# One core, an attention and feed-forward block: the order of loads and constants ahead of the chunk loop

## The chip, the cores and the metric

The kernel runs on one core of a Trainium2 chip. The metric is the device time of one execution in microseconds (us), less is better. The core's engines run separate instruction streams: TensorE (PE, with weight loads shown as PEld), VectorE (DVE), ScalarE (ACT), GpSimd (POOL) and SyncE (SP). DMAs are issued by SP, ACT or POOL and move data on 16 DMA engines that all queues share.

## The reference

`x` is 16 x 256 tokens of 128 features, 4096 tokens in all. Two layers follow each other, each with a norm before and after and a residual:

```
x = x + layernorm(attn(layernorm(x)))
x = x + layernorm(ffn(layernorm(x)))

attn(x):  normed = layernorm(x) * ln_g + ln_b
          v, gate = split(silu(normed @ W_h + b_h));  qk = silu(normed @ W_qk + b_qk)
          quad_q, lin_q, quad_k, lin_k = qk * os_gamma[h] + os_beta[h]
          # in groups of 32 tokens; rel_pos_bias[i, j] = rel_emb[bucket(i, j)] * sqrt(128)
          attn = relu(quad_q @ quad_k.T / 32 + rel_pos_bias) ** 2
          out = attn @ v + lin_q @ (lin_k.T @ v) / n       # n = 256 tokens of a row
          return (gate * out) @ W_out + b_out + x
ffn(x):   h = silu(x @ w1.T * s1) * (x @ w2.T * s2)        # 128 -> 512
          h = gelu(h @ h1.T * sh1);  h = gelu(h @ h2.T * sh2)
          return h @ w3.T * s3                              # 512 -> 128
```

## The kernel before

The tokens are worked in eight chunks of 512 (four tiles of 128 tokens). A loop runs over chunks 1 to 6; step i does the feed-forward part of chunk i-1, the output projection of chunk i and the attention of chunk i+1. The last chunk is done after the loop in two halves. What the change touches lies ahead of the loop: there the constants are loaded, the attention of chunks 0 and 1 is done, and the weights are prepared. Every engine's stream is written out by hand, and semaphores are the only order between them; an instruction that waits holds up all that stand behind it on its engine.

The streams ahead of the loop, with the lines of the kernel before:

- SP issues, in this order: chunk 0 of `x` (`x_res`, L276), chunk 1 of `x` (`x_in1`, L284; the profile calls it `x_in`), the vectors (`vec`, L285), the attention weights (`att`, L286), the identity (`ident`, L287), the output weights (the second part of `att`, L288), the feed-forward weights (`ffn`, six pieces, L290, 2.75 MB) and chunk 2 of `x` (L270).
- ACT issues the one-hot table and `rel_emb` (L665, L666), and the two broadcast biases (L670, L671).
- PE first runs `WARM_UP` products whose results nobody reads (L475), then the product that looks up the relative bias (L483), bias products of the raw attention weights (L489, L494), the transposes of chunk 0 (L312), two more products that nobody reads, and the projections qk, gate and v (L321 to L346, L332 to L334), similarities (L352), linear scores (L361, L365) and the mix (L379).
- Projections and feed-forward products work in pairs of a rounded operand ("hi") and its remainder ("lo"). The attention weights are scaled by `ln_g` on DVE (L916, written into `gelu_t`), rounded on ACT (L680, L686), and their remainders made on DVE (L923, L938). For `x_hat` the same is done by ACT L624 (`xt_hi`) and DVE L795 (`xt_lo`).
- The relative bias: ACT scales the looked-up row (`rel_row`, L675, one partition of 1024 numbers, 32 x 32). POOL then issues four DMAs (L1118) that write it into the four diagonal blocks of `rel_bias` (128 x 128, elsewhere -1e38), and DVE waits for all four before `bias_similarities(0)` (L808).
- The rounded feed-forward weights `ffn_hi` come from DRAM again, by six DMAs of POOL that convert (L1122). PE waits for all six ahead of the loop. ACT sums the low halves of the plain `ffn` pieces (L636), to choose between two versions of the loop.

`WARM_UP` is 5. The norm of a tile is `bn_stats`, `bn_aggr` (DVE), and `rsqrt` in two steps on POOL (L1053 or L1056, L1061). On POOL the order is: root of chunk 0, the four bias DMAs, root of chunk 1 (`root_x(1)`), the six converting DMAs, `add_b_out(0)` (L1076).

Of the kernel before, what the change touches and what calls it, by code (L numbers as in the profile page):

```python
# [28 lines left out]
P = 128  # L29
# [5 lines left out]
GROUP = 32  # L35
CHUNK = 512
CHUNKS = TOKENS // CHUNK
TILES = CHUNK // P
# [6 lines left out]
WARM_UP, WAIT_SPLIT, WAIT_WEIGHTS = 5, 2, 4  # L45
# [22 lines left out]
F32 = mybir.dt.float32  # L68
# [9 lines left out]
def build(nc, x, att_w, ffn_w, vectors, bias_v, b_out, rel_emb, one_hot, identity, out):  # L78
    ctx = ExitStack()
    with ctx:  # L80
        def sb(name, shape, dt=F32):
            return ctx.enter_context(nc.sbuf_tensor(name, shape, dt))

        def sem(name):
            return ctx.enter_context(nc.semaphore(name))
# [12 lines left out]
        rel_row = sb("rel_row", [1, GROUP * GROUP])  # L98
        rel_bias = sb("rel_bias", [P, P])
# [96 lines left out]
        rel_ps, rel_row_set, rel_bias_in, gqk_set = (  # L196
            sem("rel_ps"), sem("rel_row_set"), sem("rel_bias_in"), sem("gqk_set"))
# [32 lines left out]
        def col(c, n=1):  # L230
            return vec[:, c:c + n]
# [32 lines left out]
        def _(sp):  # L264
# [19 lines left out]
            sp.dma_start(x_in1[:, :, :], x_chunks[1]).then_inc(x1_loaded, 16)  # L284
            sp.dma_start(vec[:, :], vectors).then_inc(vec_in, 16)  # L285
            sp.dma_start(att[:, 0:WOUT], att_w[:, 0:WOUT]).then_inc(att_in, 16)  # L286
            sp.dma_start(ident[:, :], identity).then_inc(ident_in, 16)  # L287
            sp.dma_start(att[:, WOUT:ATT_COLS], att_w[:, WOUT:ATT_COLS]).then_inc(out_w_in, 16)  # L288
            for p, (a, b) in enumerate(FFN_PIECES):
                sp.dma_start(ffn[:, a:b], ffn_w[:, a:b]).then_inc(ffn_in[p], 16)  # L290
# [454 lines left out]
        def _(dve):  # L745
# [34 lines left out]
            def x_normalize_twice(i):  # L780
                name, n, source = x_norm_of(i)
                dve.wait_ge(rstd_done[name], n + 1)
                normalize(name, x_hat, of(source), x_hat_set, root=TILES)
# [113 lines left out]
            def z_normalize(f, b=B_TOK, tiles=range(TILES)):  # L897
# [12 lines left out]
                              ALU.subtract).then_inc(b_less_g_set, 1)  # L910
            dve.wait_ge(x1_loaded, 16)
# [3 lines left out]
            dve.wait_ge(att_in, 16)  # L915
            dve.tensor_scalar(att_g, att[:, 0:WOUT], col(C_LNG), None, ALU.mult).then_inc(att_scaled, 1)  # L916
            x_normalize_twice(0)
            dve.wait_ge(bn_done["x"], 1)
            for t in range(TILES):
                last = dve.bn_aggr(mv["x"][:, t, :], bn["x"][:, t, :])  # L920
            last.then_inc(mv_done["x"], 1)
            dve.wait_ge(att_rounded, 1)
            dve.tensor_tensor(att_lo[:, WG:WOUT], att_g[:, WG:WOUT], att_hi[:, WG:WOUT].bitcast(F32),  # L923
                              ALU.subtract).then_inc(att_split, 1)
# [10 lines left out]
                                     ALU.mult, ALU.add).then_inc(att_scaled, 1)  # L935
            quadratic_heads(0)
# [3 lines left out]
            dve.wait_ge(rel_bias_in, 16 * (P // GROUP))  # L940
# [101 lines left out]
        def _(pool):  # L1042
# [21 lines left out]
            def root_x(i):  # L1064
                name, n, source = x_norm_of(i)
                if follows_another(i):
                    root(name, n, twice=True)
                else:

                    root(name, 0, once=False, twice=True)  # L1070
# [43 lines left out]

            pool.wait_ge(rel_row_set, 2)
            for g in range(P // GROUP):
                s = slice(g * GROUP, (g + 1) * GROUP)
                pool.dma_start(rel_bias[s, s], rel_row[:, :].rearrange("p (k q) -> p k q", q=GROUP)  # L1118
                               ).then_inc(rel_bias_in, 16)
            root_x(1)  # L1120
            for p, (a, b) in enumerate(FFN_PIECES):
                pool.dma_start(ffn_hi[:, a:b], ffn_w[:, a:b]).then_inc(ffn_hi_in[p], 16)  # L1122
            pool.wait_ge(bout_in, 16)
            add_b_out(0)
# [94 lines left out]
```

## Time and profile before

| | |
|---|---|
| median of 3 runs | 300.65 us (299.87 to 301.42) |
| the profiled execution's own time | 300.79 us |
| its span, first to last instruction | 299.0 us |
| mean granted TensorE clock | 0.989 |
| PE busy | 281.3 us (94%) |
| DVE busy | 232.5 us (78%) |
| ACT busy | 177.7 us (59%) |
| POOL busy | 121.0 us (40%) |
| the loop's first product (L406) starts at | 40.07 us |

The span is counted from the first instruction that the profile shows; some 1.8 us of the execution's time lie around it. Busy shares are means over the whole span, most of which is the loop; the stretch ahead of the loop is the first 40 us. Times in the rows are us from the span's start. A row of the timeline has the start, the busy time of the group, the engine and line, what is written and read, the count, and in brackets how long the engine was idle before it and what ended that.

### The profile page before, as it was taken

The page shows a single profiled execution, that of the slowest core. Times are in us where ns is not written, and L with a number is a line of the kernel's source. Part 1 is how long each engine was busy: PE and PEld are TensorE (multiplying, and loading weights), DVE is VectorE, ACT ScalarE, POOL GpSimd, SP SyncE. Part 2 cuts the span into 40 slices and gives each one's busy share as a digit, 9 for nine tenths or more (in the row PEclk, how much of TensorE's full clock was granted, in tenths as well). Part 3 has the DMA queues.
Part 4 walks back from the last instruction along what each step waited for, and adds up shares of the span by engine and source line. Part 5 has one row for each costly group of instructions (what it writes and reads, how often), then busy time and mean ns, then how long its engine had stood idle before and what let it go on. Part 6 is the DMA issues. An engine that isn't in the chain of part 4 may idle for free.

```text
span 299.0 us, 4923 instructions
## 1 busy us (share of the span) xinstructions
PE 281.3 (94%) x1529; PEld 236.1 (79%) x1529; DVE 232.5 (78%) x671; ACT 177.7 (59%) x291; POOL 121.0 (40%) x164
## 2 busy tenths in 40 slices
PE   6599899999999999999999999999999999999990
PEld 2488677888888888888888888888888888778990
DVE  3576899868898689968888689968888678758754
ACT  2289444594565834595556734595556744686980
POOL 4561362325813463225723364235723334213702
PEclk9899999999999999999999999999999999999997
DMA  5994100010201020010201020010200020000011
GB/s 144 398 292 164 35 0 3 1 35 1 70 0 35 0 72 0 0 35 0 70 0 35 0 68 2 0 35 0 70 0 0 0 69 1 0 2 0 5 33 41
DMA packets 14988, 12.84 MB, mean 43 GB/s; under 512 B 992, under 2 KB 13280, under 8 KB 14976
## 3 DMA queue, kind: packets, MB, share of 16 engines
q1 hardware_dynamic: 13600, 9.45, 10.0%
q0 software_dynamic: 992, 2.90, 2.9%
q10 hardware_dynamic: 384, 0.33, 0.5%
q8 instruction: 7, 0.11, 0.2%
q14 instruction: 5, 0.04, 0.0%
HBM read 10.57 MB, written 2.10 MB: 42 GB/s over the span
## 4 chain that ended last, share of the span: by engine, by line
PE 75%; ACT 10%; DVE 6%; DMA 2%; POOL 2%; issue 2%; SPq 0%; DVEq 0%; POOLq 0%
PE bank L406 24%; PE bank L407 23%; PE bank L379 8%; PE bank L389 4%; PE bank L361 3%; ACT L599 3%; DMA att<-in_att_w 2%; PE bank L352 2%; PE bank L365 2%; ACT gelu_t L655 2%; PE bank L469 1%; ACT z_t L663 1%; ACT qk_t L599 1%; ACT h_hi L657 1%; PE bank L312 1%
## 5 line engine op out<-in xcount | busy, mean ns | idle before, releaser
L655 ACT ACTIVATE gelu_t<-bank,vec 128x512 f32<-128x512 f32 (+1 forms) x72 | 47.2, 655 | 52.1 <-PE bank L407 51.6
L406 PE MATMUL bank<-h_hi,ffn_hi 128*128 128x512 f32 (+1 forms) x180 | 66.3, 377 | 0.5 <-DVE h_lo L876 0.5
L407 PE MATMUL bank<-h_lo,ffn_hi 128*128 128x512 f32 (+1 forms) x180 | 64.9, 369 | 0.0
L407 PE MATMUL bank<-g_lo,ffn_hi 128*128 128x512 f32 (+1 forms) x144 | 51.9, 370 | 0.0
L406 PE MATMUL bank<-g_hi,ffn_hi 128*128 128x512 f32 (+1 forms) x144 | 51.9, 370 | 0.0
L647 ACT ACTIVATE silu_h<-bank,vec 128x512 f32<-128x512 f32 (+1 forms) x36 | 23.0, 642 | 29.0 <-PE bank L407 28.9
L406 PEld LDWEIGHTS bank<-h_hi,ffn_hi 128*128 128x128 f32 x180 | 33.9, 188 | 7.2 <-POOL h_hi L1091 0.9
L407 PEld LDWEIGHTS bank<-h_lo,ffn_hi 128*128 128x128 f32 x180 | 33.9, 188 | 4.9
L890 DVE TENSOR_TENSOR h_lo<-gelu_t,h_hi 128x512 fp32r<-128x512 f32 (+1 forms) x36 | 26.7, 759 | 12.9 <-ACT h_hi L657 12.7
L1091 POOL TENSOR_SCALAR h_hi<-silu_h 128x512 fp32r<-128x512 f32 (+1 forms) x36 | 26.1, 727 | 22.7 <-DVE silu_h L870 22.1
L406 PEld LDWEIGHTS bank<-g_hi,ffn_hi 128*128 128x128 f32 x144 | 27.1, 188 | 5.1 <-issue 0.3
L407 PEld LDWEIGHTS bank<-g_lo,ffn_hi 128*128 128x128 f32 x144 | 27.1, 188 | 5.0
L379 PE MATMUL bank<-weights,v_tok 128*128 128x256 f32 x128 | 29.4, 380 | 0.1
L406 PE MATMUL bank<-x1t_hi,ffn_hi 128*128 128x512 f32 (+1 forms) x72 | 28.0, 395 | 1.0 <-DVE silu_h L870 0.5
L870 DVE SCALAR_TENSOR_TENSOR silu_h<-bank,vec,silu_h 128x512 f32<-128x512 f32 (+1 forms) x36 | 24.5, 686 | 5.1 <-ACT silu_h L647 5.1
L876 DVE TENSOR_TENSOR h_lo<-silu_h,h_hi 128x512 fp32r<-128x512 f32 (+1 forms) x36 | 23.1, 643 | 5.0 <-POOL h_hi L1091 5.0
L407 PE MATMUL bank<-x1t_lo,ffn_hi 128*128 128x512 f32 (+1 forms) x72 | 26.2, 369 | 0.0
L890 DVE TENSOR_TENSOR g_lo<-gelu_t,g_hi 128x512 fp32r<-128x512 f32 (+1 forms) x36 | 23.4, 663 | 3.6 <-ACT g_hi L657 3.5
L379 PEld LDWEIGHTS bank<-weights,v_tok 128*128 128x128 f32 x128 | 23.6, 190 | 3.1 <-issue 0.2
L1083 POOL TENSOR_SCALAR head_t<-qk_t,vec 128x512 f32<-128x512 f32 x12 | 12.4, 1038 | 32.6 <-ACT qk_t L599 32.6
L657 ACT ACTIVATE g_hi<-bank,vec 128x512 fp32r<-128x512 f32 (+1 forms) x36 | 23.7, 658 | 0.0
L657 ACT ACTIVATE h_hi<-bank,vec 128x512 fp32r<-128x512 f32 (+1 forms) x36 | 23.4, 651 | 0.0
(123 smaller groups left out, 548.8 us busy)
## 6 DMA issues: line engine op xcount, KB each, us to landing
ffn<-in_ffn_w SPq DMA_DIRECT2D x5, 512.0 KB, 8.7
ffn_hi<-in_ffn_w POOLq DMA_DIRECT2D x5, 512.0 KB, 5.6
x_res<-in_x SPq DMA_DIRECT2D x8, 256.0 KB, 2.9
x_in<-in_x SPq DMA_DIRECT2D x7, 256.0 KB, 2.8
out_x<-y_out SPq DMA_DIRECT2D x7, 256.0 KB, 2.2
att<-in_att_w SPq DMA_DIRECT2D x1, 320.0 KB, 7.4
ffn<-in_ffn_w SPq DMA_DIRECT2D x1, 256.0 KB, 9.2
ffn_hi<-in_ffn_w POOLq DMA_DIRECT2D x1, 256.0 KB, 7.2
```

What stands on the lines that cost most here:

```text
L379: last = pe.matmul(bank[B_GATE[k]][:, r * ROW:(r + 1) * ROW], v_tok[:, 2 * r + t, k * P:(k + 1) * P], weights[:, r, 2 * t:2 * t + 2, :].re ...
L389: last = pe.matmul(bank[B_TOK][:, cols(t)], gated_t[:, k, cols(t)], att[:, WOUT + k * DIM:WOUT + (k + 1) * DIM], start=(k == 0), stop=(k = ...
L406: pe.matmul(ps, ffn_hi[:, w], hi, start=start, stop=False)
L407: return pe.matmul(ps, ffn_hi[:, w], lo, start=False, stop=stop)
L647: act.activation(silu_t[:, m, s], bank[b0 + 2 * m % 4][:, s], ACT.Silu, scale=col(C_S1 + m)).then_inc(silu_set, 1)
L655: act.activation(gelu_t[:, m, s], bank[b0 + m][:, s], ACT.Gelu, scale=col(scale + m))
L657: act.activation(hi[:, m, s], bank[b0 + m][:, s], ACT.Gelu, scale=col(scale + m)).then_inc(hi_set, 1)
L870: dve.scalar_tensor_tensor(h0[:, m, s], bank[b0 + 2 * m % 4 + 1][:, s], col(C_S2 + m), silu_t[:, m, s], ALU.mult, ALU.mult).then_inc(h0_se ...
L876: dve.tensor_tensor(h0_lo[:, m, s], h0[:, m, s], h0_hi[:, m, s].bitcast(F32), ALU.subtract).then_inc(h0_lo_set, 1)
L890: dve.tensor_tensor(lo[:, m, s], gelu_t[:, m, s], hi[:, m, s].bitcast(F32), ALU.subtract).then_inc(lo_set, 1)
L1083: last = pool.tensor_scalar(head_t[:, h, :], qk_t[:, :], col(C_GAMMA + h), col(C_BETA + h), ALU.mult, ALU.add)
L1091: pool.tensor_scalar(h0_hi[:, m, s], h0[:, m, s], 1.0, 0.0, ALU.mult, ALU.add).then_inc(h0_hi_set, 1)
```

## The change

`WARM_UP` goes from 5 to 7. On SP, `x_in1` is issued behind `vec`, `att` and `ident`. Behind the output weights SP waits for the finished `rel_row` and issues one DMA from it into a block of 32 x 32 (`rel_block`); the six `ffn` pieces and chunk 2 of `x` follow behind that. DVE copies the block four times into the diagonal of `rel_bias`, and the four DMAs of POOL are gone. On DVE the `bn_stats` of chunk 1 move from ahead of the weights' scaling to behind the first remainder `att_lo`, and their `bn_aggr` behind the last scaling of the v weights. On POOL `add_b_out(0)` moves ahead of the six converting DMAs, and these wait for the last plain `ffn` piece.

```diff
-WARM_UP, WAIT_SPLIT, WAIT_WEIGHTS = 5, 2, 4
+WARM_UP, WAIT_SPLIT, WAIT_WEIGHTS = 7, 2, 4
...
+        rel_block = sb("rel_block", [GROUP, GROUP])
...
             load_residual(0)
-            sp.dma_start(x_in1[:, :, :], x_chunks[1]).then_inc(x1_loaded, 16)
             sp.dma_start(vec[:, :], vectors).then_inc(vec_in, 16)
             sp.dma_start(att[:, 0:WOUT], att_w[:, 0:WOUT]).then_inc(att_in, 16)
             sp.dma_start(ident[:, :], identity).then_inc(ident_in, 16)
+            sp.dma_start(x_in1[:, :, :], x_chunks[1]).then_inc(x1_loaded, 16)
             sp.dma_start(att[:, WOUT:ATT_COLS], att_w[:, WOUT:ATT_COLS]).then_inc(out_w_in, 16)
+
+            sp.wait_ge(rel_row_set, 2)
+            sp.dma_start(rel_block[:, :], rel_row[:, :].rearrange("p (k q) -> p k q", q=GROUP)
+                         ).then_inc(rel_block_in, 16)
             for p, (a, b) in enumerate(FFN_PIECES):
                 sp.dma_start(ffn[:, a:b], ffn_w[:, a:b]).then_inc(ffn_in[p], 16)
...
                               ALU.subtract).then_inc(b_less_g_set, 1)
+            dve.wait_ge(att_in, 16)
+            dve.tensor_scalar(att_g, att[:, 0:WOUT], col(C_LNG), None, ALU.mult).then_inc(att_scaled, 1)
+            x_normalize_twice(0)
+            dve.wait_ge(att_rounded, 1)
+            dve.tensor_tensor(att_lo[:, WG:WOUT], att_g[:, WG:WOUT], att_hi[:, WG:WOUT].bitcast(F32),
+                              ALU.subtract).then_inc(att_split, 1)
             dve.wait_ge(x1_loaded, 16)
             for t in range(TILES):
                 last = dve.bn_stats(bn["x"][:, t, :], x_in1[:, t, :])
             last.then_inc(bn_done["x"], 1)
-            dve.wait_ge(att_in, 16)
-            dve.tensor_scalar(att_g, att[:, 0:WOUT], col(C_LNG), None, ALU.mult).then_inc(att_scaled, 1)
-            x_normalize_twice(0)
-            dve.wait_ge(bn_done["x"], 1)
-            for t in range(TILES):
-                last = dve.bn_aggr(mv["x"][:, t, :], bn["x"][:, t, :])
-            last.then_inc(mv_done["x"], 1)
-            dve.wait_ge(att_rounded, 1)
-            dve.tensor_tensor(att_lo[:, WG:WOUT], att_g[:, WG:WOUT], att_hi[:, WG:WOUT].bitcast(F32),
-                              ALU.subtract).then_inc(att_split, 1)
             low_x_hat(0)
...
+            dve.wait_ge(bn_done["x"], 1)
+            for t in range(TILES):
+                last = dve.bn_aggr(mv["x"][:, t, :], bn["x"][:, t, :])
+            last.then_inc(mv_done["x"], 1)
             quadratic_heads(0)
...
-            dve.wait_ge(rel_bias_in, 16 * (P // GROUP))
+
+            dve.wait_ge(rel_block_in, 16)
+            for g in range(P // GROUP):
+                s = slice(g * GROUP, (g + 1) * GROUP)
+                last = dve.tensor_copy(rel_bias[s, s], rel_block[:, :])
+            last.then_inc(rel_bias_set, 1)
+            dve.wait_ge(rel_bias_set, 1)
             bias_similarities(0)
...
             root("x0", 1)
-
-            pool.wait_ge(rel_row_set, 2)
-            for g in range(P // GROUP):
-                s = slice(g * GROUP, (g + 1) * GROUP)
-                pool.dma_start(rel_bias[s, s], rel_row[:, :].rearrange("p (k q) -> p k q", q=GROUP)
-                               ).then_inc(rel_bias_in, 16)
             root_x(1)
+            pool.wait_ge(bout_in, 16)
+            add_b_out(0)
+            pool.wait_ge(ffn_in[-1], 16)
             for p, (a, b) in enumerate(FFN_PIECES):
                 pool.dma_start(ffn_hi[:, a:b], ffn_w[:, a:b]).then_inc(ffn_hi_in[p], 16)
-            pool.wait_ge(bout_in, 16)
-            add_b_out(0)
```

## Rows read from the trace of the kernel before

**Rows 1.** Chain of waits in order of time, 0 to 27 us: start, length, what.

```profile
2.40 7.36 DMA att<-in_att_w
10.34 1.04 DVE x_hat L759 x4
...
13.50 0.43 PE bank L321
...
16.46 0.24 PE bank L346
16.70 1.13 PE bank L352 x8
```

**Rows 2.** Timeline of SP's DMA issues, 0 to 27 us.

```profile
1.30 0.50 SPq L284 DMA_DIRECT2D x_in<-in_x  x1
...
3.83 5.02 SPq L290 DMA_DIRECT2D ffn<-in_ffn_w  x6
```

**Rows 3.** The tile `x_in` up to 8 us: its DMA's time from issue to landing.

```profile
DMA to landing us min/median/max: 3.9/3.9/3.9
```

**Rows 4.** Timeline of DVE, 0 to 27 us.

```profile
4.50 0.87 DVE L748 BATCH_NORM_STATS2 bn_x<-x_res 128x6 f32<-128x128 f32 x4 [2.93 <-DMA x_res<-in_x]
...
11.57 0.52 DVE L923 TENSOR_TENSOR att_lo<-gelu_t,att_hi 128x384 fp32r<-128x384 f32 x1
12.89 0.69 DVE L795 SCALAR_TENSOR_TENSOR xt_lo<-bank,xt_hi 128x512 fp32r<-128x512 f32 x1 [0.80 <-ACT xt_hi L624]
13.50 0.15 DVE L927 TENSOR_TENSOR bias_gqk<-bank,vec 128x3 f32<-128x3 f32 x1
...
15.61 1.00 DVE L801 TENSOR_SCALAR head_t<-qk_t,vec 128x512 f32<-128x512 f32 x2 [1.17 <-ACT qk_t L599]
...
18.36 0.69 DVE L808 SCALAR_TENSOR_TENSOR sim_b<-bank,rel_bias 128x512 f32<-128x512 f32 x1 [1.42 <-DMA rel_bias<-rel_row]
...
23.11 0.69 DVE L831 TENSOR_TENSOR gated_t<-bank,gate_t 128x512 f32<-128x512 f32 x1 [0.42 <-PE bank L379]
```

**Rows 5.** Windows: busy of PE, PEld, DVE, ACT, POOL; clock; DMA share; GB/s.

```profile
4.00:5.00 1.00, 0.35 (x2) 0.11 (x2) 0.50 (x3) 0.00 (x0) 0.00 (x0) 1.00 1.12 339
5.00:6.00 1.00, 1.00 (x3) 0.09 (x2) 0.75 (x6) 0.00 (x0) 0.00 (x0) 1.00 0.44 80
...
13.00:14.00 1.00, 1.00 (x4) 0.81 (x3) 0.98 (x3) 0.00 (x0) 0.92 (x3) 0.50 1.04 426
```

**Rows 6.** Timeline of PE, 0 to 27 us, and around 40 us.

```profile
1.62 2.50 PE L475 MATMUL bank<-h_hi 128*128 128x512 f32 x5 [1.62 <-DVE rel_bias L905]
4.78 2.23 PE L483 MATMUL bank<-hot,rel 128*1 128x512 f32 x4 [0.65 <-DMA rel<-in_rel_emb]
9.80 0.83 PE L489 MATMUL bank<-b_less_g,att 128*128 128x1 f32 x6 [2.79 <-DMA att<-in_att_w]
...
40.07 0.47 PE L406 MATMUL bank<-x1t_hi,ffn_hi 128*128 128x512 f32 x1
```

**Rows 7.** Timeline of POOL, 0 to 36 us.

```profile
6.65 1.02 POOL L1061 TENSOR_TENSOR rstd_x<-arg_x,minus_half 128x4 f32<-128x4 f32 x1
...
16.21 3.30 POOL L1122 DMA_DIRECT2D ffn_hi<-in_ffn_w  x6
22.85 1.28 POOL L1076 TENSOR_TENSOR x_norm_b<-x_norm,bout 128x512 f32<-128x512 f32 x1 [3.33 <-DVE x_norm L759]
...
30.49 0.19 POOL L1053 TENSOR_SCALAR arg_att<-mv_att 128x4 f32<-128x4 f32 x1 [6.36 <-DVE mv_att L753]
```

**Rows 8.** Timeline of ACT, 0 to 27 us.

```profile
10.79 0.58 ACT L675 ACTIVATE rel_row<-bank 1x512 f32<-1x512 f32 x1
...
21.57 1.05 ACT L636 ACTIVATE silu_h<-ffn 128x1024 bf16<-128x1024 uint16 x1
```

**Rows 9.** DMA issues: queue, count, KB each, median us from issue to landing.

```profile
ffn<-in_ffn_w SPq DMA_DIRECT2D x5, 512.0 KB, 8.7
ffn_hi<-in_ffn_w POOLq DMA_DIRECT2D x5, 512.0 KB, 5.6
...
out_x<-y_out SPq DMA_DIRECT2D x2, 128.0 KB, 2.3
...
rel_bias<-rel_row POOLq DMA_DIRECT2D x4, 4.0 KB, 4.5
```

More of the change, by code:

```diff
@@ L195, in build @@
         b_less_g_set, bias_ps, bias_added = sem("b_less_g_set"), sem("bias_ps"), sem("bias_added")
-        rel_ps, rel_row_set, rel_bias_in, gqk_set = (
-            sem("rel_ps"), sem("rel_row_set"), sem("rel_bias_in"), sem("gqk_set"))
+        rel_ps, rel_row_set, rel_block_in, rel_bias_set, gqk_set = (
+            sem("rel_ps"), sem("rel_row_set"), sem("rel_block_in"), sem("rel_bias_set"), sem("gqk_set"))
         ffn_hi_in = [sem(f"ffn_hi_in{p}") for p in range(len(FFN_PIECES))]
```

## The prediction

> **What bounds the kernel now.** I read four views in this order. The page's busy shares first: TensorE is busy for 94% of the span, so the loop is bound by it, and nothing of the loop is edited. The edit lies ahead of the loop, in the first 40.07 us, and what it saves or costs there moves the loop and the end by the same amount. Next the chain of waits of this stretch: its longest piece is the transfer of the attention weights, issued at 2.40 and landed at 9.76. Behind it come DVE's scaling and `x_hat`, then TensorE without a gap into the qk and gate products, similarities and mix [rows 1]. So the head is a chain that starts when `att` lands. TensorE sat idle 2.79 us for it [rows 6].
>
> Then the DMA queue, for why `att` lands so late. Chunk 0 of `x` was there at 4.50 [rows 4]. Chunk 1, issued at 1.30 and ahead of `att`, took 3.9 us to 5.2 [rows 2, 3]. Only 320 KB and the small vectors then lie between 5.2 and 9.76. At the 339 GB/s of the slice before, 320 KB would be about 1 us, but between 5 and 6 us the DMA engines moved 80 GB/s at a share of 0.44 [rows 5]. So the 4.6 us hold a hole whose cause the profile doesn't show.
>
> Last the waits of DVE: `bias_similarities` waited 1.42 us for the four bias DMAs [rows 4]. That looks like a second loss, but 4 us later DVE waits for TensorE's mix again, 0.42 us [rows 4], so it had caught up: TensorE, not DVE, carried the chain meanwhile.
>
> **The change part by part, against the profiled execution's 300.79 us (0.14 above the median).**
>
> *`x_in1` behind `att`.* This takes one transfer of 256 KB and one issue slot from in front of `att`. Three estimates of its worth: the slot alone is 0.55 us (1.30 to 1.85, where the next issue begins); the distance of the two landings is 5.2 - 4.5 = 0.7; 256 KB (262 thousand bytes) at 339 GB/s is 0.77 [rows 2 to 5]. The upper bound is that the hole goes too: then `x_hat` is held only by the root of chunk 0, ready at 7.67 [rows 7], against its start at 10.34, and 2.7 us are gained. The lower bound is zero: the queue order decides nothing if a late DMA engine does. I take 0.8, near the two estimates that agree, since I have no reason for the hole to close. `att` would land at about 8.96.
>
> *`x_in1` itself* is issued at about 2.8. With its own 3.9 us it lands at 6.7, with the 8.7 of a big load in the same stretch [rows 9] at 11.5. DVE asks for it after `att_lo`: that ended at 12.09, 2.3 us behind `att`, with a `bn_aggr` in between that moves away, so at about 11.2 or a little sooner. The statistics (0.87) fit into the 0.80 that DVE waits for `xt_hi` [rows 4]. The `bn_aggr` goes in front of the heads, where DVE waited 1.17. Chunk 1's root on POOL comes later, for an `x_hat` needed only after 20 us, and no longer stands behind four DMA issues. Cost 0; what lateness would cost is a rival.
>
> *Two more warm-up products.* Five took 2.50 us from 1.62, and the lookup begins at 4.78 after 0.65 us of idle time [rows 6]. Two more at 0.43 (the spacing of the half-clock products [rows 1]) are 0.86, so up to 0.2 late on a row that ACT scales long before it is needed. Cost 0.
>
> *The relative bias.* ACT finishes the row at 11.37 [rows 8], so at 10.6. One DMA of 4 KB takes between the 2.3 us of the lightly loaded stores and the 4.5 of the four it replaces [rows 9]: landed between 12.9 and 15.5 with its issue. Four copies of 32 x 32 cost between 0.15 each (the 128 x 3 add) and 0.52 (128 x 384) [rows 4]; nearer the small one, 0.6 in all, at most 2.1. DVE was free 1.42 us before `sim_b`, at 16.94, now 16.1, with the similarities not done before about 17. So the copies fill a wait, and `sim_b` gains perhaps 0.5. The gain ends at DVE's 0.42 us wait for TensorE: 0 on the chain. If the copies cost the full 2.1, DVE is 0.4 to 0.7 later than its shifted schedule, which that 0.42 mostly absorbs: at most 0.3.
>
> *The feed-forward loads behind SP's wait.* They start at about 11.05 instead of 3.83. 2.75 MB (2.88 million bytes) at 426 GB/s [rows 5] are 6.8 us, and 2 us of latency (the 2.3 of a 128 KB store less its 0.3 of data) bring the first piece by 14.3 and the last by 19.9. The upper bound is the old 8.7 per piece: first by 20.2. ACT first asks at 21.57 [rows 8], now 20.8, and for one more piece a microsecond later. Chunk 2 of `x` rides behind them and is read in the loop. Cost 0. What it costs when the cover is gone: `round_x_hat(1)` stands behind two of those sums on ACT, and TensorE behind it. The Trainium skill, "DMA: Bandwidth & Descriptors", section "Rules for kernel authors", speaks against this edit: a DMA should be issued early and waited for late, so that its fixed cost is overlapped. By that rule alone the 7.2 us of lost head start would stand in the sum, and make it 307.05; by the rows all of it is covered.
>
> *The converting loads behind `add_b_out(0)`.* That ended at 24.13 and the six issues took 3.30 [rows 7], so they now run from 23.3 to 26.6; median landing 5.6 [rows 9] gives 32, and 10 us after the first issue would still be 33.3. TensorE needs them at about 39.3. POOL's next work waited 6.36 us for DVE until 30.49 [rows 7], so the issues hide there. Cost 0, with 6 us to spare.
>
> *Sum:* 300.65 - 0.8 = 299.85 for the median.
>
> **The rivals.**
>
> *The clock stays up (1).* Between 13 and 14 us the granted clock is 0.50, the lower of its two levels, 1.2 GHz [rows 5]: TensorE had been idle for `att` until 9.80, then did six one-column products and transposes. In that state a 512-column product takes 0.43 of the chain, at full clock 0.24 [rows 1]. With earlier weights and more work before them it may not fall. Then the third qk product follows `xt_lo` (done 13.58 [rows 4]) and ends near 14.0 instead of 14.8; DVE's heads and with them the similarities start 0.7 sooner. On top of 0.8: 299.15. For it: the idle gap shrinks by 0.8. Against: the gap stays 2 us, and in the forecast the lower clock only meets the gate products instead of qk, which gives nothing back.
>
> *The hole closes (2).* `att` lands by 7.5 or so and the gain is 2 to 2.7: about 298.3, down to 297.3 with the clock as well. For it: the engines were more than half idle. Against: nothing in the rows ties that to `x_in1`.
>
> *Nothing moves (3).* `att` lands when the hole ends, whatever stands ahead of it: 300.65.
>
> *Slower (4): `x_in1` late on DVE.* Place: the wait in front of the statistics, with `xt_lo`, the bias and the heads behind it, and TensorE's third qk product behind `xt_lo`. That product began at 14.36 in the chain, 0.8 us after `xt_lo` was done, so lateness L past 11.2 costs about L - 0.7. At L = 1.5 (landing at 12.7) the gain is gone; from a landing at 14.2 on, 11.4 us after issue, the kernel is slower by over 0.5%, about 302.2. The big loads' 8.7 doesn't reach this; but the move puts it right behind the hole.
>
> *Slower (5): the feed-forward weights late.* By the rows it decides only if the second piece lands after about 21.9 and must reach 24.2 to cost 0.5%, some 13 us after the wait ends: 302.2 again. The rows give it little. It is what the Trainium skill's rule on issuing early, named above, speaks for.
>
> **How the numbers follow.** Forecast 0.42, clock 0.26, hole closed 0.15, nothing 0.08, late `x_in1` 0.07, late weights 0.02. The predicted time is the forecast's, 299.8. Half a per cent, 1.5 us, is about what a measurement can tell from no change: below 299.15 is faster, above 302.15 slower. The clock case sits on that edge (0.15 of its 0.26), the closed hole is nearly all below (0.14), and 0.07 of the forecast: faster 0.36. Slower: the larger part of the two late cases, 0.06. The rest, 0.58, is no difference. The range from 298.0 to 300.8 leaves out the deepest part of the closed hole (0.07) and most of the late cases and spread above (0.10).
>
> **What would show it.** Right: DVE's scaling starts near 8.96 and the loop's first product near 39.3; `sim_b` no longer waits for a DMA; ACT's sums and TensorE's entry to the loop wait for no load. The clock rival shows as a granted clock of 1.00 between 12 and 16 us; the closed hole as a scaling before 8.2. Wrong: `att` landing at 9.8 again, or DVE idle in front of chunk 1's statistics.

## Result: 5 us, from two places that the prediction priced too low or not at all

| | before | after |
|---|---|---|
| median | 301.01 us (299.87 to 301.42) | 295.94 us (295.59 to 296.17) |
| the profiled execution, its span | 300.79, 299.0 us | 295.82, 294.0 us |
| DVE's scaling of `att` starts (L916, now L917) | 9.79 us | 7.17 us |
| similarities start (L352, now L357) | 16.70 us | 13.57 us |
| the loop's first product (L406, now L411) | 40.07 us | 36.99 us |
| from there to the end of the span | 258.9 us | 257.0 us |

The ratio is 0.9833 [0.9814, 0.9853]: faster by 5 us, outside the range of 298.0 to 300.8. Of the 5.0 us of span, 3.1 are gained before the similarities (the products of the quadratic heads) start, and are kept up to the loop. The other 1.9 arise inside the loop, whose code is the same.

The chain of waits after, which answers to [rows 1]:

```profile
0.81 3.77 DMA x_res<-in_x
...
6.66 1.11 POOL rstd_x L1072
...
7.79 1.13 DVE x_hat L764 x4
...
10.58 0.38 PE bank L326
10.96 0.24 PE bank L329
11.20 0.50 PE bank L331
...
13.57 1.16 PE bank L357 x8
```

`att` is no longer in it. `x_hat` now waits for the root of chunk 0 on POOL, which begins with the load of `x` itself. The qk products are no longer 0.43 apart, and the gate products behind them start every 0.23 us (11.53, 11.76, below), the spacing that went with a granted clock of 1.00 before [rows 1]: TensorE ran them at 2.4 GHz.

SP's issues, DVE and PE after, which answer to [rows 2], [rows 4] and [rows 6], one timeline in each fence:

```profile
1.85 0.43 SPq L286 DMA_DIRECT2D att<-in_att_w  x1
...
2.80 0.43 SPq L288 DMA_DIRECT2D x_in<-in_x  x1
...
8.78 0.61 SPq L292 DMA_DIRECT2D rel_block<-rel_row  x1
9.43 3.26 SPq L295 DMA_DIRECT2D ffn<-in_ffn_w  x6
```

```profile
7.17 0.55 DVE L917 TENSOR_SCALAR gelu_t<-att,vec 128x640 f32<-128x640 f32 x1 [0.98 <-DMA att<-in_att_w]
...
9.30 0.86 DVE L924 BATCH_NORM_STATS2 bn_x<-x_in 128x6 f32<-128x128 f32 x4
10.44 0.69 DVE L800 SCALAR_TENSOR_TENSOR xt_lo<-bank,xt_hi 128x512 fp32r<-128x512 f32 x1 [0.28 <-ACT xt_hi L629]
...
13.78 0.72 DVE L949 COPY rel_bias<-rel_block 32x32 f32<-32x32 f32 x4
14.84 0.69 DVE L813 SCALAR_TENSOR_TENSOR sim_b<-bank,rel_bias 128x512 f32<-128x512 f32 x1 [0.34 <-PE bank L357]
```

```profile
1.62 3.35 PE L480 MATMUL bank<-h_hi 128*128 128x512 f32 x7 [1.62 <-DVE rel_bias L910]
4.94 2.12 PE L488 MATMUL bank<-hot,rel 128*1 128x512 f32 x4
7.18 0.83 PE L494 MATMUL bank<-b_less_g,att 128*128 128x1 f32 x6
...
11.53 0.39 PE L349 MATMUL bank<-xt_hi,att_hi 128*128 128x512 f32 x1
11.76 0.40 PE L350 MATMUL bank<-xt_lo,att_hi 128*128 128x512 f32 x1
```

The statistics of chunk 1 wait for nothing, the copies take 0.72 us together, and `sim_b` waits 0.34 us, for TensorE and no longer for a DMA. Between `att`'s issue and landing there are 5.3 us instead of 7.36. One more window of before, which [rows 5] leaves out, and then the windows after (busy of PE, PEld, DVE, ACT, POOL; clock; DMA share; GB/s):

```profile
6.00:7.00 1.00, 1.00 (x3) 0.08 (x1) 0.78 (x4) 0.59 (x1) 0.65 (x2) 1.00 0.55 154
```

```profile
5.00:6.00 1.00, 1.00 (x2) 0.11 (x2) 0.85 (x8) 0.00 (x0) 0.00 (x0) 1.00 0.73 227
6.00:7.00 1.00, 1.00 (x3) 0.08 (x1) 0.18 (x2) 0.59 (x1) 0.54 (x2) 1.00 0.93 253
```

227 GB/s where there were 80, and 253 where there were 154. Whether the change closes the hole or gets `att` past it is taken up behind e13. POOL and ACT after, against [rows 7] and [rows 8]:

```profile
19.51 1.28 POOL L1087 TENSOR_TENSOR x_norm_b<-x_norm,bout 128x512 f32<-128x512 f32 x1 [4.50 <-DVE x_norm L764]
20.73 3.44 POOL L1130 DMA_DIRECT2D ffn_hi<-in_ffn_w  x6
27.40 0.19 POOL L1064 TENSOR_SCALAR arg_att<-mv_att 128x4 f32<-128x4 f32 x1 [3.23 <-DVE mv_att L758]
```

```profile
18.48 1.05 ACT L641 ACTIVATE silu_h<-ffn 128x1024 bf16<-128x1024 uint16 x1
```

The converting issues hide in POOL's wait as forecast, and ACT's first sum of a plain `ffn` piece waits for no load although SP began to issue them only at 9.43.

For the loop, its period, read from two table loads of ACT (one line, one step apart), before and then after:

```profile
113.47 1.28 ACT L655 ACT_TABLE_LOAD   x1
...
147.30 1.28 ACT L655 ACT_TABLE_LOAD   x1
```

```profile
109.81 1.28 ACT L660 ACT_TABLE_LOAD   x1
...
143.35 1.28 ACT L660 ACT_TABLE_LOAD   x1
```

33.83 us a step before, 33.54 after: 0.29 us, six times, is 1.7 of the 1.9. In the page's list of groups the feed-forward products on `g_hi` and `g_lo` went from a mean of 370 ns each to 367 and 366, those on `h` from 377 and 369 to 376 and 368. Something made the products themselves shorter.

### The profile page after: what moved, and what is told of

Its sections match the earlier page's. It is cut to its first block, busy times and chain, and to the rows that moved or that the text cites. A ratio compares the mean times of both kernels' runs of the same rounds, so it can differ in the third digit from the quotient of the medians.

```text
span 294.0 us, 4928 instructions
## 1 busy us (share of the span) xinstructions
PE 279.0 (95%) x1531; PEld 235.0 (80%) x1531; DVE 234.5 (80%) x675; ACT 177.5 (60%) x291; POOL 119.4 (41%) x160
## 3 DMA queue, kind: packets, MB, share of 16 engines
q1 hardware_dynamic: 13648, 9.46, 10.5%
## 4 chain that ended last, share of the span: by engine, by line
PE 77%; ACT 11%; DVE 6%; issue 2%; POOL 2%; DMA 1%; POOLq 0%; DVEq 0%; ACTq 0%; SPq 0%
PE bank L411 23%; PE bank L412 23%; PE bank L384 9%; PE bank L394 4%; PE bank L366 3%; ACT L604 3%; PE bank L357 3%; PE bank L370 2%; ACT gelu_t L660 2%; ACT qk_t L604 2%; PE bank L474 2%; ACT h_hi L662 1%; ACT z_t L668 1%; DMA x_res<-in_x 1%; PE bank L402 1%
## 5 line engine op out<-in xcount | busy, mean ns | idle before, releaser
L411 PE MATMUL bank<-h_hi,ffn_hi 128*128 128x512 f32 (+1 forms) x180 | 66.1, 376 | 0.5 <-DVE h_lo L881 0.5
L411 PE MATMUL bank<-g_hi,ffn_hi 128*128 128x512 f32 (+1 forms) x144 | 51.5, 367 | 0.0
L412 PE MATMUL bank<-g_lo,ffn_hi 128*128 128x512 f32 (+1 forms) x144 | 51.3, 366 | 0.0
L411 PEld LDWEIGHTS bank<-h_hi,ffn_hi 128*128 128x128 f32 x180 | 34.0, 189 | 7.3 <-issue 1.3
L895 DVE TENSOR_TENSOR h_lo<-gelu_t,h_hi 128x512 fp32r<-128x512 f32 (+1 forms) x36 | 27.5, 782 | 10.7 <-ACT h_hi L662 10.6
L411 PEld LDWEIGHTS bank<-g_hi,ffn_hi 128*128 128x128 f32 x144 | 27.2, 189 | 4.7 <-issue 0.4
L411 PE MATMUL bank<-x1t_hi,ffn_hi 128*128 128x512 f32 (+1 forms) x72 | 27.9, 393 | 1.0 <-DVE silu_h L875 0.5
```

The lines of the kernel that those rows point to most:

```text
L411: pe.matmul(ps, ffn_hi[:, w], hi, start=start, stop=False)
L412: return pe.matmul(ps, ffn_hi[:, w], lo, start=False, stop=stop)
L895: dve.tensor_tensor(lo[:, m, s], gelu_t[:, m, s], hi[:, m, s].bitcast(F32), ALU.subtract).then_inc(lo_set, 1)
```

## The experiments

Medians in us; each group of runs had the kernel before beside it, and the ratio is to that. The columns on `att`, loop and step are read from one profiled execution each.

| run | kernel | median | ratio [95%] | `att` scaled at | loop starts | step |
|---|---|---|---|---|---|---|
| e1 | before, order of SP and DVE only | 297.97 | 0.9909 [0.9873, 0.9946] | 7.94 | 37.58 | |
| e2 | before, `ffn` held back only | 299.55 | 0.9949 [0.9926, 0.9972] | 8.39 | 39.02 | |
| e3 | before, 128 unused bytes | 299.42 | 0.9935 [0.9911, 0.9958] | 9.42 | 40.09 | 33.54 |
| e4 | after, `rel_block` last | 297.73 | 0.9889 [0.9865, 0.9913] | 7.00 | 36.82 | 33.80 |
| e5, e18 | after, `WARM_UP` 5 | 297.76, 296.40 | 0.9873 [0.9846, 0.9900], 0.9856 [0.9827, 0.9884] | 7.16, 8.01 | 38.90, 39.10 | |
| e6 | after, bias by four POOL DMAs | 296.28 | 0.9843 [0.9822, 0.9864] | 6.84 | 37.35 | |
| e7 | after, converting loads early | 295.99 | 0.9828 [0.9807, 0.9848] | 7.26 | 37.09 | |
| e8 | before, 128 bytes ahead of all | 300.89 | 0.9990 [0.9971, 1.0009] | 9.46 | 40.14 | 33.80 |
| e9 | after, 128 more bytes | 297.85 | 0.9908 [0.9888, 0.9927] | 7.13 | 36.97 | 33.80 |
| e10 | after, 512 more bytes | 295.89 | 0.9849 [0.9822, 0.9876] | 7.12 | 36.95 | 33.53 |
| e11 | before, `WARM_UP` 7 | 300.94 | 1.0001 [0.9985, 1.0017] | 9.34 | 40.13 | |
| e12 | before, `bout` late | 298.10 | 0.9906 [0.9884, 0.9928] | 7.20 | 38.84 | |
| e13 | after, `bout` late | 296.10 | 0.9830 [0.9807, 0.9853] | 7.09 | 36.93 | |
| e14 | before, three small edits | 296.33 | 0.9847 [0.9823, 0.9872] | 7.13 | 37.33 | |
| e15 | before, `bout` from many rows | 299.30 | 0.9917 [0.9885, 0.9950] | 7.46 | 39.26 | |
| e16 | before, `bias_raw` late | 301.70 | 1.0025 [1.0004, 1.0046] | 6.77 | 42.46 | |
| e17 | e14 with `WARM_UP` 5 | 296.89 | 0.9877 [0.9846, 0.9909] | 7.34 | 37.67 | |

### Order or hold (e1, e2)

The theory was that taking `x_in1` from in front of `att` closes the hole; the rival, that it is the loads queued behind `att`, which the change holds back.

```diff
             load_residual(0)
-            sp.dma_start(x_in1[:, :, :], x_chunks[1]).then_inc(x1_loaded, 16)
...
             sp.dma_start(ident[:, :], identity).then_inc(ident_in, 16)
+            sp.dma_start(x_in1[:, :, :], x_chunks[1]).then_inc(x1_loaded, 16)
```

(and DVE's `bn_stats` and `bn_aggr` of chunk 1 behind the scaling, as in the change)

> The kernel before, with only chunk 1 of x moved behind the identity on SP, and DVE's order to match; the feed-forward loads still follow at once. Theory A (the transfer ahead of the attention weights held them up, hole included): the weights land near 7.1 us instead of 9.8, the loop starts near 37, and the time falls by about 3 us (head alone). Theory B (the hole comes from the feed-forward loads that are issued right behind): the weights come 0.5 to 0.8 earlier and no more, the hole stays between 5 and 7.5, and the time falls by 0.8.

```diff
+            sp.wait_ge(rel_row_set, 2)
             for p, (a, b) in enumerate(FFN_PIECES):
                 sp.dma_start(ffn[:, a:b], ffn_w[:, a:b]).then_inc(ffn_in[p], 16)
```

> The kernel before, with only a wait on SP for the finished relative-bias row ahead of the six feed-forward loads; chunk 1 of x stays in front of the attention weights. Theory A: the weights still land near 9.8 and the time does not move, or rises a little. Theory B: the weights land between 7 and 8, and the time falls by 2 to 2.5 us.

Neither alone. The order brought the scaling from 9.79 to 7.94, holding back to 8.39, both together to 7.17. In time, by the ratios, the order alone is worth 2.7 us (1.6 to 3.8) and the hold alone 1.5; the whole change without its effect on the loop (e4, below) is worth 3.3. So the order carries most of the head's gain, and the two overlap. The windows of e1:

```profile
5.00:6.00 1.00, 1.00 (x2) 0.13 (x1) 0.81 (x7) 0.00 (x0) 0.00 (x0) 1.00 0.54 153
6.00:7.00 1.00, 1.00 (x2) 0.13 (x1) 0.00 (x0) 0.44 (x1) 0.76 (x2) 1.00 0.49 127
```

The hole stayed, and `att` only met less of it. So both theories name a cure and not the cause. e1 also shows the bias: with the head 2 us earlier, `sim_b` waits 1.88 us for the four DMAs, and now on the chain.

### Placement (e3, e4, e8, e9, e10)

`rel_block` takes 128 bytes of each partition, and all buffers allocated behind it move by as much: the operands of the loop's products (`x1t`, `h`, `g`), but not the weights `ffn_hi`, allocated ahead. The theory was that this shift makes the loop's products shorter, the rival that the loop gains from what the change does to the head.

```diff
+        unused_block = sb("unused_block", [GROUP, GROUP])
         rel_bias = sb("rel_bias", [P, P])
```

> The kernel before, with an unused buffer of 32 x 32 where the changed kernel has its block, so that every later buffer lies 128 bytes further on, and nothing else. Theory C (the loop's 512-column products are 5 ns closer together in the changed kernel because their operands lie elsewhere): the head is as before, a loop step takes 33.5 us instead of 33.8, and the time falls by about 2 us. Theory D (the loop's gain belongs to the execution, not to the program): no change.

```diff
-        rel_block = sb("rel_block", [GROUP, GROUP])
...
         rstd = {n: sb(f"rstd_{n}", [P, 2 * TILES]) for n in NORMS}
+        rel_block = sb("rel_block", [GROUP, GROUP])
```

> The changed kernel, with the block of 32 x 32 allocated behind all other buffers, so that these lie where they did before. Theory C: the loop step is 33.8 us again, the head stays as in the changed kernel, and 2 of the 5 us are lost: about 298. Theory D: as the changed kernel, 296.

Both say placement. A block that nobody uses gives the kernel before the short step and 1.7 us (301.1 to 299.42), its head unchanged; the change with the block at the end has the early loop start and the long step, and loses 1.8. What matters about the place was open: the operands' own address, or how far they lie from the weights.

```diff
+        unused_block = sb("unused_block", [GROUP, GROUP])
         att = sb("att", [P, ATT_COLS])
```

> The kernel before with the unused 128 bytes ahead of all buffers, so that weights and operands move together. If the spacing of the 512-column products depends on where the moving operand lies by itself, the gain of 1.7 us comes as in the run with the gap behind the weights: about 299.4. If it depends on the distance between the weights and the moving operand, nothing is gained: 301.

e8 moved weights and operands together: no gain, though its operands lie where those of e3 do, and e3 gained with its weights where they were before. So it is neither address by itself, but how the two lie to each other. Added up from the sizes of the buffers in between, each rounded up to 32 bytes (an assumption; no trace shows addresses), the distance from `ffn_hi` to `h0_hi` is 384 bytes over a multiple of 512 before, and 0 over it after.

```diff
         rel_block = sb("rel_block", [GROUP, GROUP])
+        unused_block = sb("unused_block", [GROUP, 32])
         rel_bias = sb("rel_bias", [P, P])
```

(32 columns in e9, 128 in e10)

> The changed kernel with an unused block of 128 bytes a partition between rel_block and rel_bias: the loop's operands lie 256 bytes further from the weights than before the change, the distance being 128 over a multiple of 512 (384 over before the change, 0 after it). If the products are quick only where that distance is a multiple of 512: the loop step is 33.8 us again and the time is 297.7, as with the block allocated last. If the kernel before merely had an unlucky distance, and any other does: 33.54 and 295.9.

> The changed kernel with an unused block of 512 bytes a partition there: the distance is again a multiple of 512. If that is the rule: step 33.54 us, time 295.9, no difference from the changed kernel. If the gain belongs to the one address or to the small gap: 33.8 and 297.7.

The page's group of the products on `g_lo` in e9 and then in e10 (count; busy us, mean ns):

```profile
L413 PE MATMUL bank<-g_lo,ffn_hi 128*128 128x512 f32 (+1 forms) x144 | 51.8, 370 | 0.0
```

```profile
L413 PE MATMUL bank<-g_lo,ffn_hi 128*128 128x512 f32 (+1 forms) x144 | 51.3, 366 | 0.0
```

128 bytes over a multiple is as long as 384 over it, and with 512 more bytes it is short again, 295.89 against 295.94 after. Of the distances tried (0, 128 and 384 over a multiple of 512) only the multiple is short, and 512 more bytes change nothing; 256 over it was not tried, and why it is so isn't shown. Every buffer behind the block moved with the operands, so that it is these two buffers and no other pair is the likeliest reading, since the products themselves got shorter, but it wasn't isolated.

### The other parts of the change (e5, e6, e7, e11, e17, e18)

```diff
-WARM_UP, WAIT_SPLIT, WAIT_WEIGHTS = 7, 2, 4
+WARM_UP, WAIT_SPLIT, WAIT_WEIGHTS = 5, 2, 4
```

> The changed kernel with five warm-up products instead of seven. If the two more products are what keeps TensorE's clock up through the projections of chunk 0, the qk products fall back to the 0.43 us spacing in at least some executions, and the time rises by 0.3 to 0.7 us. If the earlier attention weights alone do that, the time stays at 296 (less than 0.3 us apart).

> The changed kernel with WARM_UP 5 a second time, with more executions, since its times lay in two groups (295.9 to 296.5 and 297.6 to 298.1). If the two products are worth 1.8 us: most executions near 297.8 again. If they lay so by chance: half and half, median 296.9, so that the products are worth about 1.

The reverse edit on the kernel before:

> The kernel before with WARM_UP 7 and nothing else. If the two products are worth something by themselves: TensorE's rate rises before the qk products, which are then 0.23 apart and not 0.43, and the time is 300.0 to 300.3 (the 0.7 of the first rival). If they only count together with weights that land early, since the idle time ahead of the bias products stays about 2.7 us: 300.9, no difference. att lands at 9.8 in either case.

On the kernel before the two products are worth nothing: 300.94. In the changed kernel they decide a toss. With five of them the times fall into two groups some 1.8 us apart: of the 12 executions of e5 and e18, six lie between 295.85 and 296.45 and six between 297.64 and 298.3, so that the two medians (297.76, 296.40) are chance; the mean of the 12, 297.07, is 1.2 above that of the changed kernel (295.91), by the ratios about 0.9. With seven, all 21 executions of the changed kernel, e6, e7, e10 and e13 lie below 297.0. The profile of e18 shows the late case, TensorE's timeline:

```profile
4.91 3.57 PE L488 MATMUL bank<-hot,rel 128*1 128x512 f32 x4 [0.79 <-DMA rel<-in_rel_emb]
...
12.33 0.63 PE L326 MATMUL bank<-xt_hi,att_hi 128*128 128x512 f32 x1
12.75 0.63 PE L329 MATMUL bank<-xt_hi,att_lo 128*128 128x512 f32 x1
13.18 0.63 PE L331 MATMUL bank<-xt_lo,att_hi 128*128 128x512 f32 x1
13.61 0.46 PE L349 MATMUL bank<-xt_hi,att_hi 128*128 128x512 f32 x1
```

The lookup took 3.57 us, 2.12 in the changed kernel, and the qk products are 0.42 apart up to 13.6: TensorE was still at the spacing of 1.2 GHz, after five products and an idle 0.79. (`att` landed 0.85 later in this execution than in that of e5, where it was as early as after; the loop started nearly as late in both, 38.90 and 39.10.) The seven products of the change ran into the lookup without a gap. The column of the granted clock doesn't show this (it reads 1.00 in these microseconds of e18); the spacing of the products does. Neither e5 nor e18 has a profile of the early case; e17, with five products too (296.86), has one:

```profile
5.20 3.57 PE L484 MATMUL bank<-hot,rel 128*1 128x512 f32 x4 [1.07 <-DMA rel<-in_rel_emb]
...
12.19 0.39 PE L345 MATMUL bank<-xt_hi,att_hi 128*128 128x512 f32 x1
12.42 0.39 PE L346 MATMUL bank<-xt_lo,att_hi 128*128 128x512 f32 x1
```

The lookup took 3.57 us there as well, but the gate products are 0.23 apart and the loop starts at 37.67. So by these profiles the two groups differ in whether the rate rose ahead of the projections or among them, and not in the lookup.

```diff
+            pool.wait_ge(rel_row_set, 2)
+            for g in range(P // GROUP):
+                s = slice(g * GROUP, (g + 1) * GROUP)
+                pool.dma_start(rel_bias[s, s], rel_row[:, :].rearrange("p (k q) -> p k q", q=GROUP)
+                               ).then_inc(rel_block_in, 16)
             root_x(1)
```

(in the changed kernel, without the load into `rel_block` and the copies; the block itself stays allocated)

> The changed kernel with the relative bias written by four POOL DMAs as before, and no block and no copies; the feed-forward loads still wait for the row. If the bias was worth nothing on the chain even in the faster head (as forecast), 296. If the head is now so early that the four transfers end behind the similarities and hold up the mix, sim_b waits for a DMA again and the time rises by 0.3 to 1.5 us.

```profile
16.17 0.69 DVE L811 SCALAR_TENSOR_TENSOR sim_b<-bank,rel_bias 128x512 f32<-128x512 f32 x1 [2.39 <-DMA rel_bias<-rel_row]
```

`sim_b` waits 2.39 us for the four DMAs, and the loop starts 0.36 us later (37.35 against 36.99). The time is 0.3 more, which the intervals of the two ratios alone would not tell apart. So nearly all of the wait is caught up, as the prediction had it of the 1.42 before, and a rest is left now that the head is shorter.

```diff
+            for p, (a, b) in enumerate(FFN_PIECES):
+                pool.dma_start(ffn_hi[:, a:b], ffn_w[:, a:b]).then_inc(ffn_hi_in[p], 16)
             pool.wait_ge(bout_in, 16)
             add_b_out(0)
-            pool.wait_ge(ffn_in[-1], 16)
-            for p, (a, b) in enumerate(FFN_PIECES):
-                pool.dma_start(ffn_hi[:, a:b], ffn_w[:, a:b]).then_inc(ffn_hi_in[p], 16)
```

> The changed kernel with the six converting DMAs where they were on POOL, in front of the add of the output bias and without the wait for the plain load. If the converting loads only need to be done before the loop, nothing moves: 296. If they take bandwidth from the plain pieces that ScalarE sums and from chunk 2 of x, ScalarE's sums wait and the time rises by 0.5 us or more.

295.99 against 295.94: worth nothing, as forecast.

### What makes the hole (e12 to e16)

Ahead of the hole ACT issues two broadcasts, `bias_raw` and `bout`: each reads one row of DRAM 128 times, once for each partition. `bout` is needed only at 20 us.

```diff
-            act.dma_start(bout[:, :], b_out.partition_broadcast(P)).then_inc(bout_in, 16)
...
             scale_rel_row(1)
+            act.dma_start(bout[:, :], b_out.partition_broadcast(P)).then_inc(bout_in, 16)
```

> The kernel before with the broadcast of bout issued behind ACT's second row scaling, some 9 us later: it takes 128 rows of 512 bytes out of the time in which the DMA engines move little. If the broadcasts make the hole: att lands at 8 to 9 and the time falls by 0.8 to 1.8. If only SP's own queue makes it (order and what is queued behind): att at 9.8 and 300.9.

```profile
5.00:6.00 1.00, 1.00 (x2) 0.15 (x2) 0.85 (x8) 0.00 (x0) 0.00 (x0) 1.00 0.92 264
6.00:7.00 1.00, 1.00 (x2) 0.13 (x1) 1.00 (x6) 0.15 (x1) 0.48 (x2) 1.00 1.09 398
```

One line moved, and the windows of e12 show no hole: 264 and 398 GB/s where the kernel before moved 80 and 154, with `x_in1` still ahead of `att` and the `ffn` loads right behind it. The scaling starts at 7.20, as in the change, and the median gains 2.7 us without any of its moves. (The profiled execution is the slowest of six, 300.06: its first two qk products are 0.42 apart, and its loop starts only 1.2 us sooner than before.)

```diff
-            act.dma_start(bout[:, :], b_out.partition_broadcast(P)).then_inc(bout_in, 16)
+            act.dma_start(bout[:, :], identity).then_inc(bout_in, 16)
```

> The kernel before with bout filled by a plain load of 128 rows of the identity, of the same size and at the same place in ACT's stream, so that each packet reads another row; b_out itself is left out. If it is the reading of one row by 128 packets that stalls the DMA engines: the hole closes, att lands at 7.2 to 8 and the time is 298 to 299. If it is the place or number of ACT's loads, whatever they read: att at 9.8 and 300.9.

```diff
-            act.dma_start(bias_raw[:, :], bias_v.partition_broadcast(P)).then_inc(bias_in, 16)
...
             scale_rel_row(1)
+            act.dma_start(bias_raw[:, :], bias_v.partition_broadcast(P)).then_inc(bias_in, 16)
```

> The kernel before with the other broadcast, bias_raw, issued late, and bout's left early. If bout's own transfer is slow: the hole stays, att lands at 9 to 9.8, time 300 to 300.9. If it is the number of loads on ACT's queue, or any broadcast: the hole closes as it did with bout late, att at about 7.2 and 298.1.

The windows of e15, then of e16:

```profile
5.00:6.00 1.00, 1.00 (x2) 0.13 (x1) 0.85 (x7) 0.00 (x0) 0.00 (x0) 1.00 1.04 283
6.00:7.00 1.00, 1.00 (x2) 0.13 (x1) 0.75 (x4) 0.23 (x1) 0.56 (x2) 1.00 1.03 362
```

```profile
5.00:6.00 1.00, 1.00 (x2) 0.13 (x1) 0.85 (x8) 0.00 (x0) 0.00 (x0) 1.00 0.89 283
6.00:7.00 1.00, 1.00 (x2) 0.13 (x1) 0.99 (x5) 0.38 (x1) 0.75 (x2) 1.00 1.12 406
```

In e15 (it leaves `b_out` itself out) the number, size and order of all loads are as before; only the rows that `bout` reads differ, and the hole is closed: 283 and 362 GB/s, scaling at 7.46. So it is what `bout` reads, one row 128 times, that holds the engines up, and not ACT's queue. The 128 rows are of another tensor; 128 rows at `b_out`'s own place were not tried. (The median of e15 is above that of e12, but the two lie across each other, 297.28 to 299.69 and 297.28 to 300.06, and in its trace the qk products are 0.43 apart up to 14 us.) In e16 `bout`'s broadcast stays early and `bias_raw`'s goes, and the hole is closed too: it takes both, one behind the other; a single broadcast early, either of them, didn't show it. One execution was profiled of each kernel, but they agree: with both broadcasts early and the order of before (before, e3, e8, e11) 49 to 124 GB/s between 5 and 6 us and a scaling at 9.34 to 9.79; with `bout` late or from many rows, or `bias_raw` late (e12, e14 to e17), 264 to 338 GB/s and 6.77 to 7.46. The time of e16 is not better, since what was moved is needed sooner, DVE's timeline:

```profile
14.94 0.42 DVE L930 TENSOR_TENSOR bias_sum<-bank,bias_raw 128x256 f32<-128x256 f32 x1 [4.00 <-DMA bias_raw<-in_bias_v]
```

Issued at 8.21 behind the `ffn` loads, it landed 6.7 us later, and its wait of 4.00 us stands ahead of the heads. The profiled execution is the slowest of ten (303.5, median 301.70): behind TensorE's wait of 3.98 us for the heads the granted clock is 0.50 up to 21 us, and the loop starts at 42.46. Here "behind the big loads" is what costs, which the prediction had looked for at the wrong load.

The edit of e12 in the changed kernel:

> The changed kernel with the broadcast of bout issued late as well (behind ACT's second row scaling). If that broadcast makes the hole, att lands at about 6.2 instead of 7.1, but x_hat is held by the root of chunk 0, done at 7.77, so the chain gains nothing: x_hat at 7.8, the loop's first product at 36.9, time 295.9, within 0.3 of the changed kernel. If something besides x_hat still hangs on att or on the other loads: up to 0.9 less, 295.0.

Nothing more in the changed kernel, 296.10. `att` didn't come earlier either, and not at the 6.2 that was expected, DVE's timeline:

```profile
7.09 0.55 DVE L917 TENSOR_SCALAR gelu_t<-att,vec 128x640 f32<-128x640 f32 x1 [1.02 <-DMA att<-in_att_w]
```

That `x_hat` is held by the root of chunk 0, so that an earlier `att` would have nowhere to go, was thus not put to the test (after the change the scaling ends at 7.72 and the root at 7.77). In the changed kernel the broadcast no longer decides when `att` lands.

The single DMA packets in the traces show how; a row of `att` is 2560 bytes, one of `bout` 512, and each has 128. Before, `bout`'s packets are spread from 4.94 to 9.16 us, and `att`'s first starts among them, at 5.21. In the change `bout`'s are spread as well, from 5.01 to 7.49, but `att`'s start at 4.18, and 59 of the 128 ahead of `bout`'s first; in e1 it is 54. (`att`'s last ends at 6.84, and at 6.73 in e13.) So the change doesn't close the hole: it gets nearly half of `att`'s reads in front of it. In e2 `att`'s first still starts at 5.37, but the last ends at 7.99 instead of 9.37, with no `ffn` packet in between; before, the engines moved 1112 thousand bytes between 5.0 and 9.76, of which 328 were `att` and 516 `ffn`. With no `bias_raw` ahead of it (e16) `bout` is done from 4.47 to 4.99, and from 128 rows (e15) from 4.98 to 6.42. Why one broadcast behind the other is so slow isn't shown.

```diff
-WARM_UP, WAIT_SPLIT, WAIT_WEIGHTS = 5, 2, 4
+WARM_UP, WAIT_SPLIT, WAIT_WEIGHTS = 7, 2, 4
...
+        unused_block = sb("unused_block", [GROUP, GROUP])
         rel_bias = sb("rel_bias", [P, P])
...
-            act.dma_start(bout[:, :], b_out.partition_broadcast(P)).then_inc(bout_in, 16)
...
             scale_rel_row(1)
+            act.dma_start(bout[:, :], b_out.partition_broadcast(P)).then_inc(bout_in, 16)
```

> Three small edits to the kernel before and none of the moves on SP, DVE and POOL: bout's broadcast late, an unused block of 128 bytes ahead of rel_bias, WARM_UP 7. If the broadcast and the placement carry the gain: x_hat at 7.8, loop step 33.54, and 300.9 - 2.7 - 1.7 = 296.5; if the two products keep TensorE's rate up here too, some 0.5 to 1 less, 295.5 to 296.0, as fast as the changed kernel. If the moved loads are needed: 298 or more.

The same with `WARM_UP` left at 5:

> The three small edits without the warm-up: bout's broadcast late and the block of 128 bytes, WARM_UP left at 5. If the two products keep TensorE's rate up as in the run with WARM_UP 5: the qk products are 0.43 apart in the profile, the loop starts 1.5 us later, and the median is 297.8 to 298.2. If they count for nothing once att lands early, as bout's late broadcast alone (298.1, of which the placement should take 1.7) suggests: 296.4.

Three small edits give 296.33, all but the 0.4 us of the bias, without a single move on SP, DVE or POOL. Its `sim_b` waits 2.34 us for the four DMAs and the loop starts at 37.33, as in e6. Without the warm-up (e17), four executions of six lie between 296.12 and 296.91 and two at 298.25 and 298.41: the same toss. No version tried beats the changed kernel by more than the measurement can tell; e10 (295.89) and e7 (295.99) are level with it.

## Why the prediction was wrong, by its own steps

**"I take 0.8, near the two estimates that agree, since I have no reason for the hole to close."** This is the step that failed. Its cost was mis-sized: the order alone, which the 0.8 was for, measured 1.85 at the scaling and 2.7 in time (e1), and with the hold 3.1 are gained at the similarities, 2.6 of it by `x_hat` (10.34 to 7.79). All three estimates treated the transfers behind the hole as a queue that moves on by what is taken out. What the order did was to start 54 of `att`'s 128 reads (59 in the whole change) ahead of the broadcast `bout`. The gain came to the size of the bound of 2.7 that was set beside them, but not in its way: the hole did not close. The reading behind it was wrong too: not "Only 320 KB and the small vectors" lay between 5.2 and 9.76, but `bout`, the `ident` and output weights, and half a million bytes of `ffn`. "Nothing in the rows ties that to `x_in1`" was right: e12 and e15 tie it to two broadcasts on ACT's queue, which stood in the code and in the page's list of DMA issues, and which the prediction named nowhere. With them left in place, the order and the hold each still bring `att` forward (e1, e2), and together enough that the root of chunk 0 takes over.

**"Cost 0" for `x_in1` itself and for the feed-forward loads** held, and neither late case came: the statistics waited for nothing (landing 6.0 us after issue, below the 8.7 of its upper bound), and `ffn`'s first sum at 18.48 found its piece there. The hold even helped `att`, by 1.4 us (e2). So the rule on issuing early, from the Trainium skill's "DMA: Bandwidth & Descriptors", section "Rules for kernel authors", didn't decide here; the 307.05 that the prediction drew from it counts the whole lost head start, while the Trainium skill's rule speaks of the fixed setup cost. In e16, where a load needed early was issued late, being late cost 4.00 us of waiting.

**"Two more warm-up products. Cost 0."** No cost, and no place for a gain either. Once `att` is early, all 21 executions with seven lie in the faster group and half of the 12 with five, which is worth 0.9 to 1.2 us on average (e5, e18); on the kernel before they are nothing (e11). The rival of the clock was right that the rate would be 2.4 GHz, and put its worth at 0.7; between `x_hat` and the similarities the chain is 0.6 shorter (6.36 to 5.78).

**The relative bias: "0 on the chain"** was off by 0.3 to 0.4 for the shorter head (e6, e14); on the kernel before it was not tried by itself. The four copies, estimated at 0.6, took 0.72. **The converting loads: 0**, and measured so (e7).

**"Nothing of the loop is edited"**, in the first paragraph, is the second step that failed. The code wasn't, but the place of its operands was: 1.7 to 1.9 us (e3, e4, e9). Without the placement the time is 297.73 (e4), inside the second rival's reach, "298.3, down to 297.3 with the clock".

## What to carry to other kernels

A stretch in which the DMA engines are half idle while loads wait is a stall with a cause, and not a queue to be priced by its bytes: look at what each transfer reads, issue broadcasts of one DRAM row apart, or behind what the head waits for, and put the load that the chain waits for in front. That a change shortens a wait at a stall doesn't show that it removed the stall. A new buffer is an edit to every kernel line that uses a buffer allocated behind it: measure it with and without padding (a distance of a multiple of 512 bytes was the short one here), or put the new buffer last, before a gain or loss is put down to what it is for. When the first chain of a kernel gets shorter, go through the next holders (the root at 7.77, the bias DMAs) before moving more.

## What the runs showed of the hardware

- Two broadcasts of one row each (128 reads of 1 KB, then 128 of 512 bytes) issued one behind the other held the DMA engines to 80 GB/s between 5 and 6 us, and the second one's packets lay from 4.94 to 9.16 us; with the second reading 128 different rows it was 283 GB/s, and 4.98 to 6.42 (e15). Without the first (e16), the second took from 4.47 to 4.99.
- Products of 512 columns on `g_hi` and `g_lo` took 370 ns in the mean, and 366 to 367 where 128 or 640 bytes were put between weights and operands, but not with 256: 0.29 us in a step of 33.8.
- TensorE's rise to 2.4 GHz after five warm-up products came ahead of the projections in one profiled execution (e17, gate products 0.23 apart) and among them in two (e5, e18, qk products up to 0.43 apart); the times fall into two groups 1.8 us apart, and the granted clock in the rows reads 1.00 in both.
